# A graph kernel's build block: order of gathers, buffers of the edge sums, and where the inverse degrees are made

### What is the reference?

```python
# 3125 nodes, 50000 edges sorted by dst, 128 features; src and dst are index lists
def layer0(x, src, dst, W, b, gamma, beta):
    agg = segment_sum((x @ W)[src], dst, num_segments=n)
    deg = clip(segment_sum(ones, dst, num_segments=n), 1.0)
    out = agg / deg[:, None] + b + x
    return gelu(layernorm(out) * gamma + beta)

def layer1(h, e, src, dst, W1, W2, W3):            # applied twice
    agg = segment_sum((h[src] + e) @ W1.T, dst, num_segments=n)
    deg = segment_sum(ones, dst, num_segments=n)
    return leaky(agg / maximum(deg, 1.0)[:, None] + where(deg == 0, h @ W3.T, h @ W2.T))

# layer2: mean over the incoming neighbours once more (SAGE);
# layer3: an encoder, five GRU steps, each with a segment_sum over the edges, and a decoder
x = layernorm(x + layer0(x, ...))
x = layernorm(x + layer1(layer1(x, edge_attr_128, ...)))
x = layernorm(x + layer2(x, ...))
x = layernorm(x + layer3(x, ...))
```

### Which lines change?

For group 0, the gather of the row, the gather of the edges and (for the edge windows) their gather are issued before the row gathers of groups 1 to 4; the counting for those groups is done after block 1 of the one-hots, and their keys two blocks later each. Edge sums and degrees have two buffers in SBUF each, and the semaphores of their stores are one per buffer. `turn` stands before `quad` within a unit. The inverse degrees are made at the end of the build block, and the copies `double` of the half tiles stand behind the first loads of the layers.

```diff
@@ -37,8 +37,8 @@
 QUAD = 4
 NQ = (NE + QUAD - 1) // QUAD
 ERING = 8
-LAST_QUAD_AT = 135
-KEYS_AFTER = {2: 1, 5: 2, 8: 3, 11: 4}
+LAST_QUAD_AT = 134
+KEYS_AFTER = {4: 1, 7: 2, 10: 3, 13: 4}
 B = 125
 ET = E // B
...
@@ -122,7 +122,7 @@
         iota_e = sb("iota_e", [P, 32], F32, build)
         ones_bf = sb("ones_bf", [P, 128], BF16, build)
         HOTS = BLK * 128 + BLK * T * W
-        EDGE_ROOM = KE * 128 + 128 + 2 * QUAD * WE
+        EDGE_ROOM = KE * 128 + 128 + 4 * QUAD * WE + 3 * T
...
@@ -208,9 +208,30 @@
         at += KE * 128
         erows = spare[:, at:at + 128]
         at += 128
-        stage, edegs = spare[:, at:at + QUAD * WE], spare[0:1, at + QUAD * WE:at + 2 * QUAD * WE]
+        stage = [spare[:, at + QUAD * WE * k:at + QUAD * WE * (k + 1)] for k in range(2)]
         at += 2 * QUAD * WE
+        edegs = [spare[0:1, at + QUAD * WE * k:at + QUAD * WE * (k + 1)] for k in range(2)]
+        at += 2 * QUAD * WE
+        dg = spare[0:B, at:at + 3 * T].rearrange("p (k e) -> p k e", k=3)
+        at += 3 * T
         assert at == EDGE_ROOM
+        degs_in, rdeg_step, rdegs_out = sem("degs_in"), sem("rdeg_step"), sem("rdegs_out")
+
+        def invert(dve, before):
+
+            dve.wait_ge(degs_in, 16 * before + 16)
+            dve.tensor_scalar(dg[:, 1, :], dg[:, 0, :], 1.0, None, ALU.max).then_inc(rdeg_step, 1)
+            dve.wait_ge(rdeg_step, 3 * before + 1)
+            dve.reciprocal(dg[:, 2, :], dg[:, 1, :]).then_inc(rdeg_step, 1)
+            dve.wait_ge(rdeg_step, 3 * before + 2)
+            dve.scalar_tensor_tensor(out=dg[:, 0, :], in0=dg[:, 0, :], scalar=0.0, in1=dg[:, 2, :],
+                                     op0=ALU.is_gt, op1=ALU.mult).then_inc(rdeg_step, 1)
+
+        def store_inverse(sp, before):
+            sp.dma_start(dg[:, 0, :], degs[0:1, 0:N].rearrange("o (p e) -> (o p) e", p=B)).then_inc(degs_in, 16)
+            sp.wait_ge(rdeg_step, 3 * before + 3)
+            sp.dma_start(rdegs[0:1, 0:N].rearrange("o (p e) -> (o p) e", p=B), dg[:, 0, :]).then_inc(rdegs_out, 16)
+            sp.wait_ge(rdegs_out, 16 * before + 16)
 
         s_hot = [hots[:, r * HOTS:r * HOTS + BLK * 128].rearrange("p (j c i) -> p j c i", c=128, i=2) for r in range(RING)]
         m_hot = [hots[:, r * HOTS + BLK * 128:(r + 1) * HOTS].rearrange("p (j c i) -> p j c i", c=T * W, i=2)
...
-        esum_taken, sums_out, tail_free = sem("esum_taken"), sem("sums_out"), sem("tail_free")
+        erows_taken, quad_turned = sem("erows_taken"), sem("quad_turned")
+        esum_taken, edges_out, tail_free = sem("esum_taken"), [sem("edges_out0"), sem("edges_out1")], sem("tail_free")
         unit_banks = PS[0:4] + PS[6:7]
         key_bank = PS[7]
...
@@ -270,6 +291,9 @@
                                  a["attr"][bass.ds(first, KE * SLOTS), :]
                                  .rearrange("(p i) f -> p (i f)", i=KE)).then_inc(efeat_in[j % ERING], 16)
                 sp.wait_ge(pads_out, 32)
+                for i in range(2):
+                    sp.wait_ge(edges_out[i], 32 * ((NQ + 1 - i) // 2))
+                store_inverse(sp, 0)
                 sp.wait_ge(keys_flag, 1)
                 load_flag("sp", sp)
...
@@ -350,11 +374,6 @@
                 lo(3)
                 dve.wait_ge(efrom_out, 1)
                 dve.tensor_copy(rows_i[0:1, 0:NE], PS[5][0:1, 0:NE]).then_inc(erows_ready, 1)
-                dve.wait_ge(row_in[2], 16 * (W - 1))
-                for k in range(1, W):
-                    count_in_row(k)
-                starts(1, W - 1)
-                index_pairs(1, W - 1)
                 for g in range(4, MG):
                     lo(g)
...
@@ -379,6 +398,13 @@
 
                 dve.wait_ge(consts2, 5)
                 dve.wait_ge(consts, 8)
+                def later_starts():
+                    dve.wait_ge(row_in[2], 16 * (W - 1))
+                    for k in range(1, W):
+                        count_in_row(k)
+                    starts(1, W - 1)
+                    index_pairs(1, W - 1)
+
                 late = []
                 for b in range(NB):
                     n = min(BLK, NW + 1 - BLK * b)
@@ -400,6 +426,8 @@
                     for k in late + due[:1]:
                         edge_hot(k)
                     late = due[1:]
+                    if b == 1:
+                        later_starts()
                     if b in KEYS_AFTER:
                         keys_of(KEYS_AFTER[b])
...
@@ -412,6 +440,7 @@
                 dve.wait_ge(vec_in, 16)
                 bi, bh = vcol["L3_gnn_gru_bih"], vcol["L3_gnn_gru_bhh"]
                 dve.tensor_tensor(gbias[:], vec[:, bi:bi + 2], vec[:, bh:bh + 2], ALU.add)
+                invert(dve, 0)
                 dve.wait_ge(keys_flag, 1)
...
@@ -439,21 +468,19 @@
                 pool.memset(epsc[:], EPS).then_inc(consts, 1)
                 pool.memset(skey[:, NW:NW + 1], -1.0)
                 pool.memset(mkey[:, NW:NW + 1], -1.0).then_inc(consts, 1)
-                iota(iota_s[:], [[1, 128], [0, 2]])
-                iota(iota_m[:], [[1, T * W], [0, 2]])
                 iota(iota_e[:], [[1, 32]])
                 pool.wait_ge(row_ready, 1)
                 indirect(rows[:, 0:B], "dst", row_idx[:, 0:1], row_in[0])
                 pool.wait_ge(row_ready, 2)
                 indirect(rows[:, B * W:B * (W + 1)], "dst", row_idx[:, W:W + 1], row_in[1])
-                pool.wait_ge(row_ready, 3)
-                for k in (1, 2):
-                    indirect(rows[:, B * k:B * (k + 1)], "dst", row_idx[:, k:k + 1], row_in[2])
+                iota(iota_s[:], [[1, 128], [0, 2]])
+                iota(iota_m[:], [[1, T * W], [0, 2]])
                 pool.wait_ge(start_ready, 1)
                 indirect(got[:, 0:2 * SLOTS], "edges", start_i[:, 0:1], win_in[0])
                 pool.wait_ge(start_ready, 2)
                 indirect(got_e, "dst", start_i[:, W:W + 1], erow_in)
-                for k in (3, 4):
+                pool.wait_ge(row_ready, 3)
+                for k in range(1, W):
                     indirect(rows[:, B * k:B * (k + 1)], "dst", row_idx[:, k:k + 1], row_in[2])
                 pool.wait_ge(start_ready, 3)
                 for g in range(1, W):
@@ -462,11 +489,11 @@
                     n = len(quad_windows(k)) * WE
                     at = QUAD * WE * k
                     pool.wait_ge(erows_taken, 2 * k + 2)
-                    pool.dma_start(degs[:, at:at + n], edegs[:, 0:n]).then_inc(degs_out, 16)
+                    pool.dma_start(degs[:, at:at + n], edegs[k % 2][:, 0:n]).then_inc(edges_out[k % 2], 16)
                     pool.wait_ge(esum_taken, k + 1)
-                    pool.dma_start(sums[:, at:at + n], stage[:, 0:n]).then_inc(sums_out, 16)
-                pool.wait_ge(degs_out, 16 * NQ)
-                pool.wait_ge(sums_out, 16 * NQ)
+                    pool.dma_start(sums[:, at:at + n], stage[k % 2][:, 0:n]).then_inc(edges_out[k % 2], 16)
+                for i in range(2):
+                    pool.wait_ge(edges_out[i], 32 * ((NQ + 1 - i) // 2))
                 pool.memset(chunk_of_adj(NC - 1)[:, :, N - C0[NC - 1]:], 0.0).then_inc(tail_free, 1)
                 load_flag("pool", pool)
...
@@ -542,10 +569,10 @@
                     pe.wait_ge(m_ready, b + 1)
                     for u in units_of(b):
                         unit(b, u)
+                        if u - 2 in quad_at:
+                            turn(quad_at[u - 2])
                         if u in quad_at:
                             quad(quad_at[u])
-                        if u - 2 in quad_at:
-                            turn(quad_at[u - 2])
                     if b in KEYS_AFTER:
                         turn_keys(KEYS_AFTER[b])
...
@@ -590,8 +617,9 @@
                     act.wait_ge(edeg_done, k + 1)
                     if k:
                         act.wait_ge(quad_turned, k)
-                        act.wait_ge(degs_out, 16 * k)
-                    act.activation(edegs[:, 0:WE * n].rearrange("p (q d) -> p q d", d=WE),
+                    if k >= 2:
+                        act.wait_ge(edges_out[k % 2], 32 * (k // 2))
+                    act.activation(edegs[k % 2][:, 0:WE * n].rearrange("p (q d) -> p q d", d=WE),
                                    PS[4][0:1, 128:128 + 32 * n].rearrange("p (q d) -> p q d", d=32)[:, :, 0:WE],
                                    ACT.Copy).then_inc(erows_taken, 1)
                     act.activation(erows[0:32 * n, :], PS[4][0:32 * n, 0:128], ACT.Copy).then_inc(erows_taken, 1)
@@ -599,9 +627,7 @@
                 def take_sums(k):
                     n = len(quad_windows(k))
                     act.wait_ge(quad_turned, k + 1)
-                    if k:
-                        act.wait_ge(sums_out, 16 * k)
-                    act.activation(stage[:, 0:WE * n].rearrange("p (q d) -> p q d", d=WE),
+                    act.activation(stage[k % 2][:, 0:WE * n].rearrange("p (q d) -> p q d", d=WE),
```

(46 more changed lines are left out.)

### Where does the old version spend its time?

How to read it: one execution, slowest core, us unless ns; L and a number is a source line. 1 busy time by engine, 2 the same in 40 slices (tenths; PEclk the granted TensorE clock), 3 DMA queues, 4 the chain that set the end, 5 groups by cost and what they waited for, 6 DMA issues and landing times.

```text
span 1140.3 us, 18055 instructions
## 1 busy us (share of the span) xinstructions
PE 1039.2 (91%) x7176; PEld 660.9 (58%) x7176; DVE 470.5 (41%) x833; ACT 333.5 (29%) x714; POOL 59.5 (5%) x105
## 2 busy tenths in 40 slices
PE   3667577899899999989999999999999999999988
PEld 3455465566655665665555556555655655665555
DVE  4877765233423334352222234333343423433343
ACT  1455556244500010120105223222322322222252
POOL 5322221100000000000000000000000000000000
PEclk8788977999899999999999999999999999999995
DMA  6577872211111111200010000000000000000011
GB/s 174 161 238 238 255 232 80 56 30 35 41 39 44 41 29 51 56 21 15 23 57 6 1 1 1 0 0 0 0 0 0 0 0 0 0 1 1 1 57 57
DMA packets 36453, 58.21 MB, mean 51 GB/s; under 512 B 6673, under 2 KB 18947, under 8 KB 36388
## 3 DMA queue, kind: packets, MB, share of 16 engines
q1 hardware_dynamic: 31940, 51.23, 15.0%
q0 software_dynamic: 3296, 2.90, 1.0%
q10 hardware_dynamic: 1152, 3.19, 0.8%
HBM read 50.45 MB, written 6.43 MB: 50 GB/s over the span
## 4 chain that ended last, share of the span: by engine, by line
PE 77%; DVE 3%; issue 1%; ACT 1%; DMA 1%; SPq 0%; DVEq 0%; ACTq 0%
PE acc L986 25%; PE acc L987 24%; PE g L1128 10%; PE g L996 3%; PE g L1014 3%; PE g L1005 2%; PE g L1071 2%; PE m L179 1%; PE acc L179 1%; PE acc L984 1%; PE acc L1072 1%; PE g L1107 1%; PE g L1101 0%; PE acc L1173 0%; PE g L1090 0%
## 5 line engine op out<-in xcount | busy, mean ns | idle before, releaser
L986 PE MATMUL acc<-adj,msg 128*128 128x400 f16 (+1 forms) x1728 | 566.1, 330 | 2.7 <-PEq L651 2.7
L987 PE MATMUL acc<-adj,msg 128*128 128x400 f16 (+1 forms) x1728 | 565.7, 330 | 0.0
L986 PEld LDWEIGHTS acc<-adj,msg 128*128 128x128 f16 x1728 | 171.2, 99 | 126.2 <-issue 6.8
L987 PEld LDWEIGHTS acc<-adj,msg 128*128 128x128 f16 x1728 | 169.6, 98 | 128.1 <-issue 18.5
L1128 PE MATMUL g<-chunk,wT 128*128 128x400 f16 (+1 forms) x720 | 131.4, 329 | 0.0
L1128 PEld LDWEIGHTS g<-chunk,wT 128*128 128x128 f16 x720 | 70.4, 98 | 48.1 <-issue 0.2
L1528 DVE SCALAR_TENSOR_TENSOR chunk<-g,vec,chunk 128x400 f32<-128x400 f32 (+1 forms) x40 | 25.0, 624 | 177.0 <-ACT chunk L1307 177.0
L1209 ACT ACTIVATE chunk<-g 128x400 f32<-128x400 f32 (+1 forms) x40 | 19.8, 496 | 180.8 <-PE g L996 180.7
L1307 ACT ACTIVATE chunk<-g,gbias 128x400 f32<-128x400 f32 (+1 forms) x40 | 23.4, 586 | 151.7 <-PE g L1128 151.7
L1390 DVE TENSOR_TENSOR chunk<-acc,chunk 128x400 f32<-128x400 f32 (+1 forms) x32 | 18.1, 565 | 113.1 <-PE acc L1072 75.7
L1296 ACT ACTIVATE chunk<-acc 128x400 f16<-128x400 f32 (+1 forms) x40 | 19.8, 496 | 140.0 <-PE acc L984 140.0
(11 more groups left out here) (168 smaller groups left out, 1176.0 us busy)
## 6 DMA issues: line engine op xcount, KB each, us to landing
adj<-in_attr_dram SPq DMA_DIRECT2D x125, 256.0 KB, 3.9
chunk<-inverse_degrees SPq DMA_DIRECT2D x28, 200.0 KB, 3.4
x_transposed<-hT SPq DMA_DIRECT2D x14, 200.0 KB, 3.5
chunk<-edge_sums_transposed SPq DMA_DIRECT2D x14, 200.0 KB, 3.6
edge_sums_transposed<-hots POOLq DMA_DIRECT2D x31, 50.0 KB, 3.2
chunk<-x_transposed SPq DMA_DIRECT2D x7, 200.0 KB, 2.4
msg<-x_transposed SPq DMA_DIRECT2D x7, 200.0 KB, 4.0
out_dram<-hT SPq DMA_DIRECT2D x7, 200.0 KB, 1.9
```

The lines of the kernel that those rows point to most:

```text
L986: pe.matmul(acc[b][:, 0:CWS[c]], msg[:, s, 0, :], rhs, start=(s == 0), stop=False)
L987: pe.matmul(acc[b][:, 0:CWS[c]], msg[:, s, 1, :], rhs, start=False, stop=False)
```

### What were the times without the change?

| | us |
|---|---|
| time, median of 3 runs | 1136.09 |
| time of the profiled execution | 1142.42 |
| span of the profiled execution | 1140.3 |
| TensorE busy (matmul) | 1039.2 (91%) |
| VectorE busy | 470.5 (41%) |
| ScalarE busy | 333.5 (29%) |
| GpSimd busy | 59.5 (5%) |
| HBM read, written | 50.45 MB, 6.43 MB |

### Faster or slower?

The kernel now needs 1.6% less time.

The changed kernel takes 1119.08 us (median of 4 runs, 1116.29 to 1121.25) against 1134.89 us before (4 runs, 1129.85 to 1138.67): a ratio of 0.984, 95% interval 0.9806 to 0.9875. It is faster by about 16 us by the medians and 18 us by the ratio (14 to 22 us by its interval). The forecast was 1107 us.

A forecast was written before the change was run, and what follows sets the result against it. The prediction took the first 210 us, the build, to be held by degree stores, then by feature loads and their ring. Quads 19, start 6 and transition 4 sum to 29 us: 1136 - 29 = 1107 us, range 1096 to 1120 us.

The forecast's parts named there:

- The main cause of the gain: Build: with two buffers ScalarE's 49.6 us wait for degree stores should vanish; not all of TensorE's 37.7 us come back.
- The step that failed: Build quads: 3.8 us for each of 31 quads, against about 4.4 us now, 19 us less.
- a danger in the moved gathers: Early build: the moved gathers might stall the keys of group 1; part of the case for about 1138 us.
- The rate before: Build: about 4.4 us per quad now, from 157 units in 159 us at 4.35 units per quad.
- The start: Start of the build: keys of group 0 start some 6 us earlier, limited by their own gather; 6 us.
- The transition: Build to layers: TensorE's 3.1 us wait for the first scaled chunk goes, with some lower-clock matmuls; 4 us.
- The strongest way to the other side: Build: feature loads or ring already pace it, gathers stall group 1's keys; about 1138 us; chance 0.07 within 1%.

### Why was the prediction right in its direction and 12 us too low?

**The main cause of the gain** was named rightly. With one buffer, ScalarE waited 49.6 us for stores of the degrees to land, and TensorE's transpose and VectorE's next one-hots stood behind it. With the second buffers alone taken out of the changed kernel it took 1132.04 us in place of 1119.08 us, and ScalarE waited 49.7 us again: 13 of the 16 us gained are theirs.

**The step that failed** was the size of that gain, "I take 3.8 us for each of 31 quads: 19 us less". The quads took 135.1 us in place of 144.3 us, 9.2 us less. Two things are in that.

First, a new wait that the prediction had not priced. The late edge gathers stand in GpSimd's program ahead of the stores of the first quads. With the quads starting 10.3 us earlier, ScalarE copied the first degrees out at 28.9 us, but their store was issued only at 39.8 us, and TensorE stood still for 8.5 us. The prediction saw a danger in the moved gathers, but at the keys of group 1; it came at the stores behind them, on the same engine. With the gathers set between the stores the wait went and the kernel took 1110.69 us; of these 8 us some 3 to 5 are the wait's, as the last feature matmul came 4.3 us earlier and two of its four runs had a higher clock.

Second, the pace of the quads. Without that hole a quad takes (135.1 - 8.5) / 31 = 4.08 us; with the old order, where there is no hole, 4.07 us. The prediction began from the rate of the fastest 10 us (293 GB/s, so 3.5 us) and added 0.3 us for the ring of eight feature buffers, with no row for that size. The ring sets more. It holds two quads, so the loads of a quad wait for the end of the quad two before. An estimate from rows of the changed kernel: 1.1 us for the feature matmuls of a quad, 1.7 us from their end to the start of the fourth load's issue (106.0 to 107.7 us in one case), and from issue to landing 4.1 us in the median and 5.8 us at most, make 6.9 to 8.6 us for two quads; 8.2 us were measured in the mean. In that case the quad began at 104.91 us, the fourth load was issued at 107.7 us and took 4.4 us, and the quad that needed it began at 112.31 us, 7.4 us after the first. That the ring and not the rate of the DMA engines was the limit was shown by giving it 16 buffers with the same bytes: TensorE's waits for features fell from 25.6 to 5.3 us, the last feature matmul started at 149.6 in place of 161.5 us, and a quad took 3.65 us. Halving the bytes with eight buffers brought the last feature matmul forward by 12.0 us too, since a shorter load shortens the same way round (2.2 in place of 4.1 us from issue to landing), but it left 11.9 us of those waits with the DMA engines only 0.53 busy. Without its hole of 6.9 us a quad took 3.75 us there. The same estimate gives only 5.0 to 6.7 us for two quads with such loads, so other limits paced most of its quads; which ones is not shown.

The rate before was off as well: "about 4.4 us now" was a mean over all units, but a quad took 144.3 / 31 = 4.65 us, since the units behind the last quad go faster. That error hid part of the other one: with 4.65 us and the same 3.8 us the step would have given 26 us and the sum about 1100 us. The measured 1119.08 us lies 1 us inside the upper end of the forecast range, and part of that is luck.

**The start** of the keys of group 0 was forecast 6 us earlier and came 10.3 us earlier. VectorE no longer waited 9.98 us for the row gathers of the later groups nor counted them first, as the step said. But the limit by which the step cut this down to 6 us, the keys' own gather, did not bind: that gather was issued at 14.72 us (14.51 us before the change), ahead of the first feature loads at 17.77 us, and had landed when VectorE came to the keys at 20.31 us. The earlier start hardly reached the end. With the old order put back the kernel took 1122.16 us, so the order is worth about 3 us, where 6 were forecast and where the noise alone is as large: the quads then start 9.6 us later, meet no hole, and end 0.6 us later.

**The transition** from the build to the layers was forecast at 4 us, as the inverse degrees are ready beforehand. The first centring matmul on a scaled chunk came 12.5 us after the first matmul of the layers in place of 15.3 us, and 11.5 to 12.8 us after it in the six other kernels with early inverse degrees, so some 3 us are clear. The layers' span fell by 2.5 us between the two profiles, which is within what it varies by without this part (937 to 943 us). No run took this part out by itself, so its worth in the kernel's time is not shown.

**The strongest way to the other side**, in which every gain turns into another wait and the time is 1138 us, came true in part: the earlier start and a part of the pace went into other waits, the gain of the buffers did not; and it was stores, not keys, that stood behind the gathers.

A store of the degrees (0.4 KB) landed 3.6 us after its issue in the median of 60 to 140 us, and with half the feature bytes 2.3 us. The Trainium skill, page "DMA: Bandwidth & Descriptors", section "Latency and other measured facts", has the latency of HBM rise at high load; the two medians fit that. The same page of the Trainium skill, section "Anatomy of one DMA — SWDGE (gpsimd) path", gives a DMA of GpSimd about 2.0 us and its bytes at 436 GB/s, so 2.0 us for such a store, an estimate from the page. The trace has 3.6 us, and the measurement decides.

### What carries over to other kernels?

A wait that goes on one engine is worth the distance to the next limit, so work out that limit as a cycle (wait for the buffer, issue, landing, use), not only as bytes over the best rate. When a stage is made to start earlier, look through the program of each in-order engine for work of the earlier stage that now stands ahead of the stage's first stores. A mean over a stretch with two kinds of work is no rate of either: take the first and last start of the instruction itself.

### What did the runs show of the hardware that was not expected?

A store of 400 bytes holds its buffer nearly as long as a load of 256 KB takes: 3.6 against 4.1 us from issue to landing while the features are loaded, and 2.3 us with half the feature bytes, so the time hangs on the other traffic. The rows of the degrees' stores from 60 to 140 us, in the changed kernel and with half the feature bytes:

```profile
DMA to landing us min/median/max: 2.2/3.6/4.5
```

```profile
DMA to landing us min/median/max: 1.6/2.3/3.6
```

And a DMA rate that looks full need not be: 282 GB/s at a share of 0.92 from 100 to 120 us became 315 GB/s at 0.95 with sixteen feature buffers in place of eight, and 268 GB/s at 0.87 from 60 to 120 us became 295 GB/s at 0.92. The median load did not take longer for it: 3.8 us from issue to landing from 60 to 140 us, against 4.1 us.
